# Last conv layer's lower additions divided between engines, and narrower transposes in the last window-attention block

### What does this kernel compute?

```python
def _L2_conv_ref(x, W1, b1, W2, b2, mask_token, Wh, bh, Wd, bd, Wu, bu):
    ...
    xc = jax.vmap(conv1)(xp, conv_w)            # 3x3, 32 -> 32 channels
    xd2 = quick_gelu(xc.transpose(0, 2, 3, 1))
    xu = jnp.einsum('bhwd,cd->bhwc', xd2, Wu) + bu
    return xu + x

def _L3_conv_ref(x, ...):                       # WS = 7, SS = 3, NH = 6
    ...                                         # layernorm, shift, windows of 49 tokens
    out = softmax(q k^T * scale + bias + mask) v, projected
    x1 = x + out
    return x1 + mlp(layernorm(x1))              # hidden 4 * 96, gelu
```

### What was edited?

In the last conv layer pieces three and four are done otherwise. Their units 0 and 1 are still added by VectorE. For units 2 and 3 TensorE adds the rows of `image` to the projected values in PSUM by a matmul with the identity, and ACT writes the sum with the bias to `image`. Piece four uses other PSUM banks than piece three. VectorE's additions of piece three move from the end of the conv layer to behind the layernorm statistics of step -2, those of piece four behind the statistics of step -1. The waits of the consumers are for fewer additions. The dummy matmuls `keep_warm` in steps -2 and -1 of the last block are gone, the transposes of quad 1 stand ahead of the scores of quad 0, and the transposes of `prob` and `att` read rows 0 to 112 and multiply by an identity of 113 columns. The first block has `ROWS` = 128 and is unchanged.

```diff
+    ROWS = SLOT + N
...
             for t in range(shape.tiles(j)):
-                last = pe.transpose(pt_bank[s][:, t * P:(t + 1) * P],
-                                    prob[s][:, t, :, :].rearrange("p e n -> p (e n)"), ident[:, :])
+                last = pe.transpose(pt_bank[s][:, t * P:t * P + ROWS],
+                                    prob[s][0:ROWS, t, :, :].rearrange("p e n -> p (e n)"), ident[0:ROWS, 0:ROWS])
...
-            transpose_quad(att_bank, att, P, shape.tiles(j)).then_inc(att_t_done, 1)
+            for t in range(shape.tiles(j)):
+                last = pe.transpose(att_bank[0:C, t * P:t * P + ROWS], att[0:ROWS, t, :], ident[0:ROWS, 0:ROWS])
+            last.then_inc(att_t_done, 1)
...
-            if k < 0 and (k > -3 or not from_image):
+            if k < 0 and not from_image:
                 keep_warm(2, banks[1])
             if k == -1:
-                before.wait_for_all(pe)
+                before.wait_for_units(pe, GROUP + 1)
+                before.wait_for_sums(pe, 4)
...
+            if k == -1:
+                before.wait_for_units(pe, GROUP + 2)
             if after:
                 query(k + 1)
             if ahead and from_image:
                 take_x(k + 3)
             if k == -3:
-                before.finish_up(pe)
+                before.up_third(pe)
+                before.sums(pe, 0)
+            if k == -2:
+                before.up_fourth(pe, (2, 3))
+                before.sums(pe, 1)
+            if k == -1 and from_image:
+                xn1_transposed(k + 2)
...
-            if further:
+            if further and (k != -1 or not from_image):
                 xn1_transposed(k + 2)
+            if k == -2:
+                before.up_fourth(pe, (0, 1))
...
+            if k == -3:                                   # ACT
+                for i in range(4):
+                    before.take_sum(act, i)
...
                 if k == -3:                               # GpSimd
                     pool.wait_ge(pads_done, 4)
-                    before.wait_for_top(pool)
+                if k < 1:
+                    before.wait_for_units(pool, min(k + 5, GROUP))
...
             if k == -2:                                   # VectorE
-                before.finish_adds(dve)
+                before.add(dve, 0)
+            if k == -1:
+                before.add(dve, 1)
...
+    final = order(LAYERS - 1)[HALVES:]
+    banks_of_final = (unit_ps, (unit_ps[2], unit_ps[3], conv_ps[1], conv_ps[0]))
...
+    def up_unit(pe, q, c):
+        b, g = final[q]
+        return pe.matmul(banks_of_final[q][c][0:C, 0:UNIT], w_up[group(c), LAYERS - 1, :], mid[group(c), b, g, :],
+                         start=True, stop=c < 2)
...
+    def sums(pe, q):
+        for c in (2, 3):
+            pe.matmul(banks_of_final[q][c][0:C, 0:UNIT], ident[0:C, 0:C], rows_of(q, c), start=False, stop=True
+                      ).then_inc(sum_in, 1)
+
+    def take_sum(act, i):
+        q, c = i // 2, 2 + i % 2
+        act.wait_ge(sum_in, i + 1)
+        act.activation(rows_of(q, c), banks_of_final[q][c][0:C, 0:UNIT].rearrange("c (r x) -> c r x", r=UNIT_ROWS),
+                       ACT.Identity, bias=b_up[:, LAYERS - 1:LAYERS]).then_inc(sum_taken, 1)
+
+    def add(dve, q):
+        for c in (0, 1):
+            dve.wait_ge(up_done, GROUP * use_of(LAYERS - 1, *final[q]) + (GROUP if q == 1 else c + 1))
+            ...
+            dve.scalar_tensor_tensor(rows, ..., b_up[:, LAYERS - 1:LAYERS], rows, ALU.add, ALU.add
+                                     ).then_inc(up_added, 1)
...
-            up(pe, n, *third)
             if n + 1 < LAYERS:
+                up(pe, n, *third)
...
-            for b, g in order(n)[:-1]:
+            for b, g in order(n)[:-HALVES] if n == LAYERS - 1 else order(n):
                 add_up(dve, n, b, g)
```

More of the change, by code:

```diff
@@ L619, in step @@
             if k == -1:
-                if from_image:
-                    pe.matmul(o_bank[:, :], ones[:, 0:P], ones[:, :], start=True, stop=True)
-                else:
+                before.wait_for_units(pe, GROUP + 4)
+                if not from_image:
                     weights.order_rel(pe, banks[4])
@@ L627, in step @@
                 score(k + 1)
+            if k == -1 and from_image:
+                pe.matmul(o_bank[:, :], ones[:, 0:P], ones[:, :], start=True, stop=True)
             if prev:
@@ L817, in step @@
             if k == 0 and from_image:
-                before.wait_for_all(pool)
+                before.wait_for_units(pool, GROUP + 4)
+                before.wait_for_sums(pool, 4)
                 for i in range(IMAGES):
@@ L1245, with __init__, wait_for_units, wait_for_sums @@
 class ConvTail:
[L1248 to L1261, removed]
+    def __init__(self, up_third, up_fourth, sums, add, take_sum, up_added, sum_taken):
+        self.up_third, self.up_fourth, self.sums, self.add, self.take_sum = up_third, up_fourth, sums, add, take_sum
+        self.up_added, self.sum_taken = up_added, sum_taken
+    def wait_for_units(self, eng, units):
+        eng.wait_ge(self.up_added, ADDS * (LAYERS - 1) + GROUP + units)
+    def wait_for_sums(self, eng, sums):
+        eng.wait_ge(self.sum_taken, sums)
 class Nothing:
@@ L1304, in front_on_act, with up_third, up_fourth, sums @@
         pass
-    def finish_up(self, pe):
+    def up_third(self, pe):
         pass
-    def finish_adds(self, dve):
+    def up_fourth(self, pe, units):
         pass
-    def wait_for_top(self, pool):
+    def sums(self, pe, q):
         pass
-    def wait_for_all(self, eng):
+    def add(self, dve, q):
+        pass
+    def take_sum(self, act, i):
+        pass
+    def wait_for_units(self, eng, units):
+        pass
+    def wait_for_sums(self, eng, sums):
         pass
@@ L1371, in dyn_conv_pair @@
     conv_done, mid_done, up_done, up_added = sem("conv_done"), sem("mid_done"), sem("up_done"), sem("up_added")
+    sum_in, sum_taken = sem("sum_in"), sem("sum_taken")
     def order(n):
@@ L1398, in add_up, with rows_of, up_third, up_fourth @@
                                      b_up[:, n:n + 1], rows, ALU.add, ALU.add).then_inc(up_added, 1)
+    final = order(LAYERS - 1)[HALVES:]
+    banks_of_final = (unit_ps, (unit_ps[2], unit_ps[3], conv_ps[1], conv_ps[0]))
+    def rows_of(q, c):
+        b, g = final[q]
+        first = UNIT_ROWS * (GROUP * g + c)
+        return image[0:C, b, first:first + UNIT_ROWS, 0:SIDE]
+    def up_unit(pe, q, c):
+        b, g = final[q]
+        return pe.matmul(banks_of_final[q][c][0:C, 0:UNIT], w_up[group(c), LAYERS - 1, :], mid[group(c), b, g, :],
+                         start=True, stop=c < 2)
+    def up_third(pe):
+        use = use_of(LAYERS - 1, *final[0])
+        pe.wait_ge(mid_done, use + 1)
+        for c in range(GROUP):
+            pe.wait_ge(up_added, GROUP * (use - 1) + c + 1)
+            up_unit(pe, 0, c).then_inc(up_done, 1)
+    def up_fourth(pe, units):
+        pe.wait_ge(mid_done, use_of(LAYERS - 1, *final[1]) + 1)
+        for c in units:
+            if c < 2:
+                pe.wait_ge(sum_taken, c + 1)
+            up_unit(pe, 1, c).then_inc(up_done, 1)
+    def sums(pe, q):
[10 more added lines that the diff above has]
+            dve.wait_ge(up_done, GROUP * use_of(LAYERS - 1, *final[q]) + (GROUP if q == 1 else c + 1))
+            rows = rows_of(q, c)
+            dve.scalar_tensor_tensor(rows, banks_of_final[q][c][0:C, 0:UNIT].rearrange("c (r x) -> c r x", r=UNIT_ROWS),
+                                     b_up[:, LAYERS - 1:LAYERS], rows, ALU.add, ALU.add).then_inc(up_added, 1)
     def turns(j):
@@ L1684, in _ @@
                 last.fold1(dve, relu_ps)
-            for b, g in order(n)[:-1]:
+            for b, g in order(n)[:-HALVES] if n == LAYERS - 1 else order(n):
                 add_up(dve, n, b, g)
-            if n + 1 < LAYERS:
-                add_up(dve, n, *order(n)[-1])
-    return ConvTail(up, add_up, up_added, order(LAYERS - 1)[-1])
+    return ConvTail(up_third, up_fourth, sums, add, take_sum, up_added, sum_taken)
 SWINS = {0: SwinShape(8, 4, 20), 3: SwinShape(7, 3)}
```

### What did one profiled run look like?

The page is one execution under the profiler, slowest core; times in us unless marked ns, Lnnn a source line. Parts: engine busy times, 40 slices in busy tenths (PEclk is TensorE's granted clock), DMA queues, the critical chain, the costliest instruction groups (busy, mean ns, idle before and its releaser), DMA issues.

```text
span 489.9 us, 15671 instructions; the slowest of 8 cores (486.4 to 489.9 us)
## 1 busy us (share of the span) xinstructions
PE 454.1 (93%) x6451; PEld 319.2 (65%) x6451; DVE 355.3 (73%) x1256; ACT 311.8 (64%) x534; POOL 286.7 (59%) x413
## 2 busy tenths in 40 slices
PE   5789999999997998998989788999999999999986
PEld 3466577776756775553253466777777777777874
DVE  7978677789749886323534889888888888888751
ACT  1467777777865877452452156777777777777751
POOL 5568588665536532063292359777777777766330
PEclk9899999999999999999999899999999999999997
DMA  6415700000000000052150000000000000000000
GB/s 136 129 14 120 141 5 3 3 2 1 3 1 3 3 1 2 5 136 69 51 157 1 1 3 1 15 14 16 14 14 15 14 16 14 15 14 16 14 14 25
DMA packets 15322, 14.93 MB, mean 30 GB/s; under 512 B 10160, under 2 KB 14036, under 8 KB 14932
## 3 DMA queue, kind: packets, MB, share of 16 engines
q1 hardware_dynamic: 11884, 11.08, 9.0%
q0 software_dynamic: 1536, 2.50, 2.1%
q10 hardware_dynamic: 1832, 0.37, 0.4%
HBM read 6.38 MB, written 2.41 MB: 18 GB/s over the span
## 4 chain that ended last, share of the span: by engine, by line
PE 80%; DVE 12%; POOL 3%; issue 2%; ACT 2%; DMA 1%; POOLq 0%; DVEq 0%; ACTq 0%
PE bank L564 15%; PE bank L574 11%; PE bank L424 9%; PE bank L511 7%; PE bank L521 7%; PE bank L498 5%; PE bank L486 4%; PE bank L469 4%; PE bank L540 4%; PE bank L476 4%; PE bank L1513 3%; PE bank L1163 2%; PE bank L1388 1%; DVE image L1397 1%; DVE first_row_max L914 1%
## 5 line engine op out<-in xcount | busy, mean ns | idle before, releaser
L762 POOL TENSOR_TENSOR first_prob<-first_prob,first_row_max 128x512 f32<-128x512 f32 (+1 forms) x39 | 38.6, 993 | 40.5 <-DVE first_row_max L914 40.3
L762 POOL TENSOR_TENSOR last_prob<-last_prob,last_row_max 128x392 f32<-128x392 f32 x48 | 40.6, 849 | 27.3 <-DVE last_row_max L914 27.3
L754 POOL TENSOR_TENSOR last_rstd<-last_moments,minus_half 98x8 f32<-98x8 f32 (+1 forms) x19 | 27.7, 1456 | 39.1 <-DVE last_moments L860 39.1
L564 PE MATMUL bank<-last_xn_t,last_w 128*128 128x392 f32 x96 | 42.9, 538 | 1.2 <-ACT last_xn_t L658 1.2
L754 POOL TENSOR_TENSOR first_rstd<-first_moments,minus_half 128x8 f32<-128x8 f32 (+2 forms) x17 | 22.2, 1308 | 35.6 <-DVE first_moments L860 35.6
L564 PE MATMUL bank<-first_xn_t,first_w 128*128 128x512 f32 (+1 forms) x78 | 40.2, 608 | 1.0 <-ACT first_xn_t L658 1.0
L785 POOL TENSOR_SCALAR last_xn<-last_x_all,last_moments,last_rstd 98x96 f32<-98x96 f32 x56 | 39.8, 719 | 1.5
L1614 POOL DMA_DIRECT2D conv_down<-conv_front x48 | 23.7, 502 | 27.0 <-ACT conv_front L1188 26.8
L574 PE MATMUL bank<-last_w,last_hid_t 128*98 128x96 f32 x384 | 37.3, 254 | 0.0
L574 PEld LDWEIGHTS bank<-last_w,last_hid_t 128*98 128x98 f32 x384 | 35.1, 169 | 2.2 <-issue 0.7
L658 ACT ACTIVATE last_prob_t<-bank 128x392 f32<-128x392 f32 x48 | 23.1, 505 | 21.0 <-PE bank L511 21.0
(11 more groups left out here) (219 smaller groups left out, 1182.6 us busy)
## 6 DMA issues: line engine op xcount, KB each, us to landing
conv_down<-conv_front SPq DMA_DIRECT2D x48, 50.8 KB, 2.4
conv_down<-conv_front POOLq DMA_DIRECT2D x48, 50.8 KB, 2.2
conv_w_hyper<-L_Wh SPq DMA_DIRECT2D x2, 1188.0 KB, 11.7
y<-last_y SPq DMA_DIRECT2D x16, 147.0 KB
first_x_all<-x SPq DMA_DIRECT2D x1, 1392.0 KB, 7.8
first_x_all<-x SPq DMA_DIRECT2D x1, 768.0 KB, 6.6
first_w<-L_w ACTq DMA_DIRECT2D x2, 144.0 KB
last_w<-L_w SPq DMA_DIRECT2D x2, 144.0 KB
```

The costliest lines, as they stand in the source:

```text
L564: pe.matmul(by_token(h_bank[i], n), w1[:, i * P:(i + 1) * P], xn2_t[:, 0:n, :, :], start=True, stop=True).then_inc(h_done, 1)
L754: last = pool.tensor_tensor(rstd[:, norms, 0:n], moments[:, 5, norms, 0:n], minus_half[0:TOKENS, norms, 0:n], ALU.pow)
L762: pool.tensor_tensor(logits, logits, row_max[:, s, 0:2 * n].unsqueeze(2).to_broadcast([P, 2 * n, N]), ALU.subtract).then_inc(sub_done, 1)
```

### What were the times without the change?

| what | value |
|---|---|
| time, median of 3 | 492.29 us (491.5 to 493.81) |
| the profiled execution: time, span of its slowest core | 491.95 us, 489.9 us |
| busy: PE, DVE, ACT, POOL | 93%, 73%, 64%, 59% |
| chain that ended last: PE, DVE, POOL | 80%, 12%, 3% |
| last conv addition (L1397) starts | 275.2 us |
| first softmax input of the last block (L908) | 284.31 us |

### Faster or slower?

The edit saved 1.4% of the run time.

The changed kernel takes 485.54 us (median of 4 runs, 485.33 to 486.04) against 492.74 us before; the two medians differ by 7.2 us. The ratio is 0.9861, 95% interval 0.9847 to 0.9875, which is a gain of 6.9 us with an interval of 6.2 to 7.5 us. The forecast was 485.1 us. In some executions one die shows a lower granted clock and the time is 6 to 13% longer; ratios and averages leave these out.

A forecast was written before the change was run, and what follows sets the result against it. The prediction took VectorE to bound the junction and TensorE, without gaps in the chain, the block after it. Its sum was 492.3 - 4.2 (junction) - 3.0 (transposes) = 485.1 us, range 482.5 to 488.5.

The forecast's parts named there:

- a junction of 4.2 us: Between last conv layer and last block: first softmax input near 280 instead of 284.3 us, a gain of 4.2 us.
- transposes of 3.0 us: Last block: 0.05 us saved a group, sixteen steps with four groups make 3.2, about 3.0 where TensorE is the limit.
- VectorE sets the pace at the junction: Between last conv layer and last block: VectorE's additions come before the copy of quad 0 and before its normalisation.
- the four additions that leave the place ahead of the first copy: Junction: piece three's additions leave VectorE's path, so the first copy moves from 271.5 to about 269.2 us, 2.3 us.
- Halving VectorE's additions by TensorE and ACT: Junction: two additions instead of four behind the statistics, 1.07 us less; two more, 1.07 us, before the second normalisation.
- GpSimd's root of 1.04 us covers two additions: Behind the first statistics: the 1.07 us is about as long as GpSimd's reciprocal root takes.
- fit into idle time: Junction: the identity matmuls on TensorE and ACT's copies fit into idle time; no time was given for them.
- their 1.76 us in the chain: Junction: the dummy matmuls, 1.76 us in the chain, go, and so does the half clock after the wait for VectorE.
- the strongest way to fail: Pipeline filling, 276 to 284 us: half clock eats the junction's gain, odd columns save nothing, 492.5 us; within 0.5% 0.08.
- 3.3 us up to the first normalisation: Junction: the first normalisation starts near 272.5 instead of 275.8 us, 3.3 us earlier.
- the two starts named for the first softmax input: End of the junction: VectorE's order sets the first softmax input near 280 us, instead of 284.3.
- The price of a column: Last block's transposes: 3.3 ns a column for each four, so 15 columns less save 0.05 us a group.

### Why was the prediction right, and where it was not?

The kernel went from 492.74 to 485.54 us; the forecast was 485.1. The main cause is a shorter junction between the last conv layer and the last attention block: from the last convolution matmul to the first softmax input it takes 11.7 instead of 16.3 us on the slowest core (16.0 to 16.3 on the others before, 11.7 on all after). It is shorter because VectorE's additions are fewer and stand later, while TensorE stays busy and keeps its full clock. The second cause is the narrower transposes: from the first to the last softmax input 177.8 instead of 180.1 us. With the transposes alone widened again the first number stayed and the second went back to 180.1, and the kernel took 487.82 us.

That the total came so close is partly luck. The forecast had a junction of 4.2 us and transposes of 3.0 us, and they measured 4.6 and 2.3: the two errors, 0.4 and 0.7 us, have opposite signs.

- VectorE sets the pace at the junction, and the place of its additions counts: forecast, and right. The forecast took 2.3 us for the four additions that leave the place ahead of the first copy; by the two traces the copy comes 2.5 us earlier. But the additions are not all of it. In the changed kernel the first transposes of windows also start 1.1 us earlier, counted from the last convolution matmul, since GpSimd waits for six additions instead of eight and a projection stands behind these transposes instead of ahead; about 1.4 us are left for the additions. This is an estimate from the two traces, and neither edit was timed alone. With only two of the four additions put back there the junction grew by 1.9 us, to 13.6, since VectorE then waits 1.51 us for the projection and later 1.17 us for GpSimd's root.
- Halving VectorE's additions by TensorE and ACT: the forecast took 1.07 us less ahead of the first normalisation (measured from copy to normalisation: 0.9 us less), and two additions more ahead of the second. With all eight on VectorE and TensorE kept busy by dummy work of the same size, the junction took 13.3 instead of 11.7 us: 1.6 us for the four additions. A pair costs about 0.9 us between copy and normalisation (4.21 and 4.20 us instead of 3.32 and 3.26), and 0.17 us come back because the first normalisation itself was shorter (0.95 instead of 1.12 us until the next copy). That GpSimd's root of 1.04 us covers two additions was right.
- The identity matmuls "fit into idle time": right, but with little to spare, since dummy matmuls of 1.9 us added to the changed kernel lengthen the junction by 1.3; and the forecast missed what the identity matmuls do there. They fill TensorE's wait and with it hold the clock. With all additions on VectorE and nothing in their place TensorE idled for more than 2 us, the granted clock stood at 0.50 (1.2 GHz) from 274 to 280 us, and the junction took 14.2 to 14.9 us, 0.9 to 1.6 more than with the wait filled.
- The dummy matmuls: the forecast counted their 1.76 us in the chain among what goes. Taken out of the kernel before, alone, they make it slower by 1.4 us (494.36 us, interval 0.7 to 2.2 us), since the half clock on the slowest core then lasts until after 284 us. This is the mechanism that the forecast had named as the strongest way to fail. It did not come about in the changed kernel because the identity matmuls do the dummies' work: with all additions on VectorE, the clock stayed at 1.00 with matmuls of that size in TensorE's wait and fell to 0.50 without them. With the dummies put back into the changed kernel the junction is 1.3 us longer at an unchanged clock of 1.00, but the time, 485.83 us, does not differ. So what their removal is worth shows in the junction, and not in the time of the slowest core.
- The sum of the junction, 4.2 us, was mis-sized by a little; it measured 4.6. It is also not the sum of the forecast's priced terms: 3.3 us up to the first normalisation and 1.76 for the dummies, less 1.07 for the later additions, give 4.0, and the half clock that goes had no price; the two starts named for the first softmax input, 284.3 and 280, give 4.3. What fell short was the part behind the first normalisation: 0.9 us forecast, 1.3 measured. A matmul of ones that stood there in the chain for 0.89 us and now stands behind the scores is not in the forecast; what it is worth was not timed.
- The transposes, taken as 3.0 us, measured 2.3. The price of a column nearly held: 0.44 to 0.39 us for a group of four, and a step went from 12.27 to 12.09 us, 0.18 us where the forecast had 0.20. What failed more is the number of steps. The forecast took about fifteen of sixteen. In the kernel before, the chain of waits is all TensorE from the scores at 301.98 to those at 460.86 us, 13 steps in 158.88 us; after the change the same 13 steps (297.76 to 454.31 us) take 156.55 us, 2.3 less, which is 13 x 0.18 and the whole gain. In the steps that fill and empty the pipeline nothing is gained.

The Trainium skill, TensorE: Matmul & The Clock Gate, section What's actually happening, says that the array is throttled by default and that activity releases it. The runs agree: with all the additions on VectorE the granted clock was 0.50 where TensorE had idled and 1.00 where it did useless matmuls in the same wait.

### What carries over to other kernels?

Where one engine's order sets the pace, ask first where its work stands, then how much of it there is: work that nobody needs at once goes behind the hand-over to another engine, where that engine's time covers it. Dummy matmuls can be dropped when real work, even cheap work moved over from a busy engine, fills the same wait; taken out alone they can cost more than they take. And a saving in each step counts only for the steps in which that engine ends last.

### What was not expected of the hardware?

The tail, from the last softmax input to the end, takes 22.5 to 25.8 us on cores that do the same work at the same time of one execution: in the changed kernel 22.5 to 22.6 us on four cores, 24.4 on one and 25.4 to 25.5 on three. The difference is the granted clock. Core 0, then core 3, in the same stretch of the tail, 12 to 18 us behind the last softmax input (columns: stretch, us, PE, PEld, DVE, ACT, POOL, PEclk, DMA, GB/s):

```profile
469.90:471.90 2.00, 0.00 (x0) 0.00 (x0) 1.08 (x5) 0.00 (x0) 0.88 (x1) 0.95 0.00 0
471.90:473.90 2.00, 1.40 (x5) 1.07 (x6) 0.43 (x1) 0.49 (x1) 1.00 (x1) 0.50 0.24 75
473.90:475.90 2.00, 2.00 (x4) 1.00 (x3) 0.00 (x0) 0.50 (x1) 0.00 (x0) 0.50 0.00 1
```
```profile
469.10:471.10 2.00, 0.00 (x0) 0.00 (x0) 1.10 (x5) 0.00 (x0) 0.87 (x1) 1.00 0.00 0
471.10:473.10 2.00, 1.42 (x7) 0.94 (x8) 0.41 (x1) 0.49 (x1) 1.00 (x1) 1.00 0.24 72
473.10:475.10 2.00, 2.00 (x15) 1.42 (x14) 0.00 (x0) 1.50 (x3) 0.00 (x0) 1.00 0.01 3
```

On both cores TensorE had idled 2.35 us just before; one core fell to half and the other did not. The last three groups of matmuls in the chain then take 7.75 us on core 0 and 4.89 on core 3, which is the difference of the tails, 25.4 and 22.6 us. The Trainium skill, TensorE: Matmul & The Clock Gate, section What's actually happening, says that the number of matmuls at the low clock at a kernel's start varies from run to run, with the phase of the clock gate; here the fall to half differs between the cores of one execution. In this profile, as in that of the kernel before, the slowest core is one with a long tail (25.4 and 25.5 us). So a kernel's time can hide a junction that is 1.3 us longer, as it did with the dummy matmuls put back into the changed kernel. Whether the shorter tails there (24.4 us at most) come from the later start of the tail or from chance was not tried.
